# Two attention blocks on 16 images: row-sum reciprocals without transfers, and keys stacked in two halves

**Profiler page.** One profiled execution on the slowest core, in us unless ns is written; L12 is line 12 of the kernel. 1 busy time (PEld: TensorE's weight loads), 2 busy tenths in 40 slices (PEclk: granted clock), 3 DMA queues, 4 the chain that ended last, 5 costly groups with the idle time before them and its releaser, 6 DMA issues.

```text
span 1822.1 us, 25657 instructions
## 1 busy us (share of the span) xinstructions
PE 1641.6 (90%) x9319; PEld 1082.2 (59%) x9319; DVE 1133.0 (62%) x1897; ACT 1076.8 (59%) x1825; POOL 1096.0 (60%) x503
## 2 busy tenths in 40 slices
PE   3889798989989898998989899998989999889978
PEld 1334365656656665665666566665656666556647
DVE  2666575756767675766767566676756666676232
ACT  1245465656656565665656566565656666556734
POOL 1077676665757666575766657477655747765720
PEclk8598899999999999999999999999999999999989
DMA  6131304140321414032140404114040411300000
GB/s 189 58 70 65 76 19 115 38 122 24 100 58 36 117 36 122 24 111 49 35 127 26 122 25 118 46 42 116 25 122 25 124 39 46 101 24 13 13 12 18
DMA packets 65837, 120.63 MB, mean 66 GB/s; under 512 B 26032, under 2 KB 26672, under 8 KB 65712
## 3 DMA queue, kind: packets, MB, share of 16 engines
q1 hardware_dynamic: 65712, 118.99, 23.3%
HBM read 76.22 MB, written 42.21 MB: 65 GB/s over the span
## 4 chain that ended last, share of the span: by engine, by line
PE 72%; DMA 11%; SPq 5%; DVE 5%; issue 3%; ACT 3%; POOL 0%; ACTq 0%; POOLq 0%; DVEq 0%
PE bank L906 13%; PE acc L846 12%; PE scores L885 11%; PE scores L828 10%; DMA k_stack<-parts_dram 9%; PE scores L872 5%; PE acc L911 3%; PE bank L911 3%; PE scores L864 3%; PE scores L865 3%; PE scores L866 3%; DVE halfmax L711 3%; SPq L432 2%; PE bank L933 2%; PE bank L915 2%
## 5 line engine op out<-in xcount | busy, mean ns | idle before, releaser
L517 POOL TENSOR_TENSOR sum<-sum,probs 128x1024 f32<-128x1024 f32 x448 | 1048.7, 2373 | 467.8 <-PE acc L846 425.0
L711 DVE TENSOR_REDUCE halfmax<-bank 128x1 f32<-128x512 f32 x1024 | 679.6, 686 | 363.7 <-PE bank L906 358.1
L553 ACT ACTIVATE probs<-scores 128x512 f32<-128x512 f32 x896 | 519.3, 600 | 458.2 <-PE scores L828 453.5
L906 PE MATMUL bank<-k_stack,q_stack 96*128 96x512 f32 x1024 | 457.3, 465 | 133.1 <-DMA k_stack<-parts_dram 104.7
L828 PE MATMUL scores<-q_stack,k_stack 97*128 97x512 f32 x1024 | 443.9, 446 | 2.3 <-DMA q_stack<-neg 2.3
L906 PEld LDWEIGHTS bank<-k_stack,q_stack 96*128 96x128 f32 x1024 | 198.4, 198 | 302.6 <-issue 179.8
L885 PEld LDWEIGHTS scores<-v,turned 128*128 128x128 f32 x1952 | 253.8, 192 | 36.9 <-ACT turned L573 17.1
L885 PE MATMUL scores<-v,turned 128*128 128x128 f32 x1952 | 260.7, 277 | 4.6 <-ACT turned L573 3.5
L846 PE MATMUL acc<-probs,v 128*32 128x512 f32 x1792 | 236.6, 642 | 0.0
L828 PEld LDWEIGHTS scores<-q_stack,k_stack 97*128 97x128 f32 x1024 | 197.0, 194 | 62.7 <-issue 37.8
L753 DVE TENSOR_REDUCE negmax<-scores 128x1 f32<-128x1024 f32 x128 | 156.5, 1222 | 59.8 <-PE scores L866 59.5
(11 more groups left out here) (86 smaller groups left out, 1318.9 us busy)
## 6 DMA issues: line engine op xcount, KB each, us to landing
q_stack<-parts_dram SPq DMA_DIRECT2D x96, 256.0 KB, 4.4
k_stack<-parts_dram SPq DMA_DIRECT2D x48, 512.0 KB, 9.4
xin<-x_dram SPq DMA_DIRECT2D x16, 512.0 KB, 3.5
x<-x_dram SPq DMA_DIRECT2D x16, 512.0 KB, 3.6
parts_dram<-q_hi SPq DMA_DIRECT2D x16, 512.0 KB, 2.6
parts_dram<-q_lo SPq DMA_DIRECT2D x16, 512.0 KB, 3.6
parts_dram<-k_hi SPq DMA_DIRECT2D x16, 512.0 KB, 2.6
parts_dram<-k_lo SPq DMA_DIRECT2D x16, 512.0 KB, 3.7
```

The source lines that it names most:

```text
L517: pool.tensor_tensor(total, total, probs[:, ring_slot(i, half, kt), 2 * two:2 * two + 2, :], ALU.add).then_inc(added[two], 1)
L553: act.activation(dst, score_bank(i, index), ACT.Exp).then_inc(exp_done, 1)
L711: dve.tensor_reduce(halfmax[:, h, t, half:half + 1], banks[p][:, :], AX.X, ALU.max).then_inc(bank_free[p][VE], 1)
L906: mm = pe.matmul(dst[:, :], qs[0:SPLIT, q_half(i, arg // FIRST), h, tile(t % 4)], ks[0:SPLIT, i % 2, h, halves(half)], start=True, stop=True)
```

**Starting point.**

- median of three runs: 1848.18 us
- profiled execution, its own time / span: 1824.1 / 1822.1 us
- TensorE busy: 1641.6 us (90%), mean granted clock 0.945
- VectorE / ScalarE / GpSimd busy: 1133.0 / 1076.8 / 1096.0 us (59 to 62%)
- k_stack reads: 48 of 512 KB: 9.4 us median from issue to landing

**Reference program.**

```python
# block 0, per image: 4 heads of 32 channels, N = 1024 positions
xn = group_norm(x, 32 groups)
q, k, v = Wq.T @ xn + bq, Wk.T @ xn + bk, Wv.T @ xn + bv
weights = softmax(q.T @ k / sqrt(128))         # per head, 1024 x 1024
x = (x + Wp.T @ (v @ weights.T) + bp) / sqrt(2)
# block 1, per image: one head of 128 channels
xn = group_norm(x, 8 groups)
q, k, v = split(qkv_w @ xn + qkv_b)
x = x + proj_w @ (v @ softmax(q.T @ k / sqrt(128)).T) + proj_b
```

**Modification.**

1. The tile `compact`, the DRAM tensor and the nine transfers per half image are gone. VectorE takes reciprocals of `rb` in place, in four pieces of 128x128, each with a gap of its own; GpSimd multiplies `mix` with `rb`, between its additions.
2. Keys are stacked in two halves with a semaphore each, and the max pieces are ordered so that the first 16 of each group of 32 read the first half only. Query stacks wait for the query parts only; the high parts are stored as soon as ScalarE has written them.
3. The gaps of many pieces are changed: 34 max pieces (27 before) are in the earlier list and 30 (37) in the later, and GpSimd's small pieces stand after other additions.

```diff
-            ("exp1", t, 0, None, first + 2, None),
+            ("exp1", t, 0, None, first + 1, None),
...
 MAX_EARLY = (
-    18, 24, 26, 28, 29, 30, 31, 32, 33, 35, 49, 50, 51, 51, 52, 54, 56, 57, 58, 61, 62, 65, 66, 67, 68, 78, 87,
+    19, 25, 27, 27, 28, 35, 36, 36, 38, 43, 44, 47, 51, 53, 53, 57, 59, 60, 64, 65, 66, 67, 67, 68, 69, 71, 76, 77,
+    78, 81, 82, 83, 86, 87,
 )
 MAX_LATE = (
-    19, 26, 27, 30, 33, 34, 35, 36, 40, 41, 42, 43, 45, 46, 46, 47, 52, 52, 54, 59, 59, 62, 64, 65, 66, 68, 69, 73,
-    74, 74, 75, 77, 79, 80, 82, 83, 85,
+    19, 24, 25, 28, 29, 30, 31, 31, 33, 34, 41, 44, 45, 47, 48, 50, 51, 54, 55, 59, 60, 62, 62, 67, 68, 69, 73, 73,
+    74, 79,
 )
...
-    ("q0", 0, 2, GAPS + 5, GAPS + 5, GAPS + 6), ("q0", 1, 2, GAPS + 6, GAPS + 6, GAPS + 6),
-    ("k0", 0, 2, GAPS + 6, GAPS + 6, GAPS + 6), ("k0", 1, 2, GAPS + 7, GAPS + 7, GAPS + 7),
-    ("v0", 0, 2, GAPS + 7, GAPS + 8, None), ("v0", 1, 2, GAPS + 16, GAPS + 17, None),
+    ("q0", 0, 2, GAPS + 5, GAPS + 5, GAPS + 5), ("q0", 1, 2, GAPS + 5, GAPS + 5, GAPS + 5),
+    ("k0", 0, 2, GAPS + 6, GAPS + 6, GAPS + 8), ("k0", 1, 2, GAPS + 7, GAPS + 7, GAPS + 8),
+    ("v0", 0, 2, GAPS + 11, GAPS + 11, None), ("v0", 1, 2, GAPS + 20, GAPS + 20, None),
...
-    ("save", 0, 0, None, 35, None), ("sums", 0, 0, 45, 45, None), ("recip", 0, 0, None, None, 51),
-    ("scale", 0, 0, None, None, 59), ("proj", 0, 0, 61, None, 61), ("stats1", 0, 0, None, None, 61),
-    ("save", 1, 0, None, GAPS + 3, None), ("sums", 1, 0, GAPS + 6, GAPS + 6, None),
-    ("recip", 1, 0, None, None, GAPS + 13), ("scale", 1, 0, None, None, GAPS + 19),
-    ("proj", 1, 0, GAPS + 20, None, GAPS + 20), ("stats1", 1, 0, None, None, GAPS + 22),
+    ("save", 0, 0, None, 34, None), ("sums", 0, 0, 45, 45, None), ("recip", (0, 0), 0, None, None, 49),
+    ("recip", (0, 1), 0, None, None, 52), ("recip", (0, 2), 0, None, None, 54), ("recip", (0, 3), 0, None, None, 57),
+    ("proj", 0, 0, 61, None, 61), ("stats1", 0, 0, None, None, 62), ("save", 1, 0, None, GAPS + 2, None),
+    ("sums", 1, 0, GAPS + 7, GAPS + 7, None), ("recip", (1, 0), 0, None, None, GAPS + 10),
+    ("recip", (1, 1), 0, None, None, GAPS + 11), ("recip", (1, 2), 0, None, None, GAPS + 15),
+    ("recip", (1, 3), 0, None, None, GAPS + 15), ("proj", 1, 0, GAPS + 19, None, GAPS + 19),
...
+ADD_THEN = {
+    2: (("scale", 1, -1),), 4: (("form", 0, 0),), 6: (("rstd", 1, -1),), 20: (("rstd", 0, 2), ("scale", 0, 0),),
+}
...
+        def max_of(n):
+            return n // FIRST * 4 + n // 4 % 4, n // 16 % 2, n % 4
...
                 for n, which in enumerate(("q0", "k0")):
+                    sp.wait_ge(hi_done[0], 4 * i + 2 * n + 2)
+                    sp.dma_start(parts_dram[2 * n], part[2 * n][:, :].bitcast(F32)).then_inc(parts_out[n], 16)
                     for piece in [(which, h, i) for h in range(2)]:
                         sp.wait_ge(bank_free[bank_of(piece)][VE], given_back(piece))
-                    for k in (2 * n, 2 * n + 1):
-                        sp.dma_start(parts_dram[k], part[k][:, :].bitcast(F32)).then_inc(parts_out, 16)
+                    sp.dma_start(parts_dram[2 * n + 1], part[2 * n + 1][:, :].bitcast(F32)).then_inc(parts_out[n], 16)
...
-            def stack_keys(i):
+            def stack_keys(i, half):
+                sp.wait_ge(parts_out[1], 32 * (i + 1))
                 for group, k in enumerate((2, 2, 3)):
-                    sp.dma_start(ks[DH * group:DH * (group + 1), i % 2, :, :].bitcast(F32),
-                                 parts_dram[k].rearrange("(h r) n -> r h n", h=HEADS)).then_inc(stacked_k, 16)
+                    sp.dma_start(ks[DH * group:DH * (group + 1), i % 2, :, halves(half)].bitcast(F32),
+                                 parts_dram[k][:, halves(half)].rearrange("(h r) n -> r h n", h=HEADS)).then_inc(
+                                     stacked_k[half], 16)
...
                     put_parts(i + 1)
-                if i:
-                    turn_sums(i - 1, 1)
-                if has0(i + 1):
                     stack_queries(i + 1, 0)
-                    stack_keys(i + 1)
-                if i:
-                    spread_reciprocals(i - 1, 1)
+                    stack_keys(i + 1, 0)
+                    stack_keys(i + 1, 1)
...
+            def scale(half, i):
+                pool.wait_ge(recip_done, 4 * (2 * i + half + 1))
+                pool.wait_ge(saved, 2 * i + half + 1)
+                pool.tensor_tensor(mix[:, halves(half)], mix[:, halves(half)], rb[:, halves(half)],
+                                   ALU.mult).then_inc(scaled, 1)
...
-            def recip(half, i):
-                dve.wait_ge(sums_in, 16 * HEADS * (2 * i + half + 1))
-                dve.reciprocal(compact[:, half, :], compact[:, half, :]).then_inc(recip_done, 1)
-
-            def scale(half, i):
...
+            def recip(half, quarter, i):
+                if quarter == 0:
+                    piece = ("sums", half, i)
+                    dve.wait_ge(bank_free[bank_of(piece)][SC], given_back(piece))
+                cut = rb[:, HALF * half + C * quarter:HALF * half + C * (quarter + 1)]
+                dve.reciprocal(cut, cut).then_inc(recip_done, 1)
...
-                    t, half, h = arg // 8, arg // 4 % 2, arg % 4
+                    t, half, h = max_of(arg)
                     if arg % FIRST == 0:
                         pe.wait_ge(stacked_q[arg // FIRST], 16 * STACK_DMAS * (i + 1))
-                        pe.wait_ge(stacked_k, 16 * STACK_DMAS * (i + 1))
+                    if arg in (0, FIRST // 2):
+                        pe.wait_ge(stacked_k[half], 16 * STACK_DMAS * (i + 1))
```

More of the change, by code:

```diff
@@ L64 @@
 BLOCK1 = [(p[0], p[1], -1) + p[3:] for t in range(KT) for p in tile_pieces(t, TILE_FIRST + TILE_GAPS * t)] + [
-    ("out", 0, -1, GAPS + 14, None, GAPS + 14), ("out", 1, -1, GAPS + 41, None, GAPS + 41),
+    ("out", 0, -1, GAPS + 13, None, GAPS + 13), ("out", 1, -1, GAPS + 42, None, GAPS + 43),
 ]
@@ L87 @@
 NEXT0 = [
-    ("stats0", 0, 2, None, None, 43), ("mean0", 0, 2, 45, None, 45), ("var0", 0, 2, 51, None, 51),
-    ("affine0", 0, 2, None, None, 62), ("norm0", 0, 2, None, GAPS + 1, None),
-    ("q0", 0, 2, GAPS + 5, GAPS + 5, GAPS + 6), ("q0", 1, 2, GAPS + 6, GAPS + 6, GAPS + 6),
-    ("k0", 0, 2, GAPS + 6, GAPS + 6, GAPS + 6), ("k0", 1, 2, GAPS + 7, GAPS + 7, GAPS + 7),
-    ("v0", 0, 2, GAPS + 7, GAPS + 8, None), ("v0", 1, 2, GAPS + 16, GAPS + 17, None),
+    ("stats0", 0, 2, None, None, 40), ("mean0", 0, 2, 46, None, 46), ("var0", 0, 2, 49, None, 49),
@@ L93 @@
+    ("affine0", 0, 2, None, None, 61), ("norm0", 0, 2, None, GAPS + 1, None),
+    ("q0", 0, 2, GAPS + 5, GAPS + 5, GAPS + 5), ("q0", 1, 2, GAPS + 5, GAPS + 5, GAPS + 5),
+    ("k0", 0, 2, GAPS + 6, GAPS + 6, GAPS + 8), ("k0", 1, 2, GAPS + 7, GAPS + 7, GAPS + 8),
+    ("v0", 0, 2, GAPS + 11, GAPS + 11, None), ("v0", 1, 2, GAPS + 20, GAPS + 20, None),
 ]
 CHAIN = [
-    ("save", 0, 0, None, 35, None), ("sums", 0, 0, 45, 45, None), ("recip", 0, 0, None, None, 51),
-    ("scale", 0, 0, None, None, 59), ("proj", 0, 0, 61, None, 61), ("stats1", 0, 0, None, None, 61),
@@ L97 @@
-    ("save", 1, 0, None, GAPS + 3, None), ("sums", 1, 0, GAPS + 6, GAPS + 6, None),
-    ("recip", 1, 0, None, None, GAPS + 13), ("scale", 1, 0, None, None, GAPS + 19),
-    ("proj", 1, 0, GAPS + 20, None, GAPS + 20), ("stats1", 1, 0, None, None, GAPS + 22),
-    ("mean1", 0, 0, GAPS + 23, None, GAPS + 23), ("var1", 0, 0, GAPS + 25, None, GAPS + 25),
-    ("affine1", 0, 0, None, None, GAPS + 26), ("norm1", 0, 0, None, GAPS + 30, None),
-    ("q1", 0, 0, GAPS + 36, GAPS + 36, GAPS + 36), ("q1", 1, 0, GAPS + 36, GAPS + 37, GAPS + 38),
@@ L103 @@
-    ("k1", 0, 0, GAPS + 38, GAPS + 38, GAPS + 38), ("k1", 1, 0, GAPS + 38, GAPS + 38, GAPS + 39),
-    ("v1", 0, 0, GAPS + 38, GAPS + 39, None), ("v1", 1, 0, GAPS + 42, GAPS + 43, None),
+    ("save", 0, 0, None, 34, None), ("sums", 0, 0, 45, 45, None), ("recip", (0, 0), 0, None, None, 49),
+    ("recip", (0, 1), 0, None, None, 52), ("recip", (0, 2), 0, None, None, 54), ("recip", (0, 3), 0, None, None, 57),
+    ("proj", 0, 0, 61, None, 61), ("stats1", 0, 0, None, None, 62), ("save", 1, 0, None, GAPS + 2, None),
@@ new lines @@
+    ("sums", 1, 0, GAPS + 7, GAPS + 7, None), ("recip", (1, 0), 0, None, None, GAPS + 10),
+    ("recip", (1, 1), 0, None, None, GAPS + 11), ("recip", (1, 2), 0, None, None, GAPS + 15),
+    ("recip", (1, 3), 0, None, None, GAPS + 15), ("proj", 1, 0, GAPS + 19, None, GAPS + 19),
+    ("stats1", 1, 0, None, None, GAPS + 20), ("mean1", 0, 0, GAPS + 22, None, GAPS + 22),
+    ("var1", 0, 0, GAPS + 23, None, GAPS + 24), ("affine1", 0, 0, None, None, GAPS + 27),
+    ("norm1", 0, 0, None, GAPS + 31, None), ("q1", 0, 0, GAPS + 36, GAPS + 36, GAPS + 37),
@@ L105 @@
+    ("q1", 1, 0, GAPS + 36, GAPS + 36, GAPS + 37), ("k1", 0, 0, GAPS + 38, GAPS + 38, GAPS + 39),
+    ("k1", 1, 0, GAPS + 38, GAPS + 38, GAPS + 39), ("v1", 0, 0, GAPS + 40, GAPS + 40, None),
```

(52 more changed lines are left out.)

**Effect.** Faster: a run takes 8.9% less time than it did.

The changed kernel takes 1681.43 us (median of four runs, 1680.04 to 1682.4) against 1844.65 us for the kernel before (1838.9 to 1850.77 over four); the ratio is 0.9114, 95% interval 0.9079 to 0.9149. The forecast was 1743 us with a range of 1715 to 1795, so the gain came, and was larger than the range allowed. The profiled execution took 1681.49 us with a span of 1679.7 us and a mean granted clock of 0.975; the one of before took 1824.1 us at 0.945.

The account below looks back on a forecast made before the run. TensorE was taken to bound the rounds, with one hole waiting for keys. About 90 us of wait, 35 us of slow clock and 5 us of head and tail, less 25 us, gave 105 us gain: 1743 us, range 1715 to 1795.

Parts of the forecast that it names:

- wait for keys: TensorE's first max matmul of the next image waits for stacked keys; about 90 us over 15 rounds would go almost wholly.
- new waits of TensorE: Reciprocals hold up max banks and GpSimd stands still before its last piece: about 1.5 us per round, some 25 us lost.
- the slow stretch behind it: The 7 us after each TensorE wait for keys, at granted clock 0.65; about 2.4 us each comes back, 35 us in all.
- three reasons for keys some 7 us earlier: No row-sum transfers ahead of key reads, query reads before key parts are stored, half the key bytes for first 16 matmuls.
- The third: In the transfer queue, key reads no longer stand behind the row-sum transfers; part of keys some 7 us or more earlier.
- the price of the multiplication: Per half image: 2.4 us of VectorE taken away against 3.6 us of reciprocals; GpSimd gets 1.2 us.
- upper bound: Whole kernel: the most the change could gain, about 130 us, including some 5 us from head and tail.

**Why the prediction was wrong in size.**

**The main cause.** TensorE had one hole in each round, a wait for the stacked keys, with a slower clock behind it. The change ends it and lets almost nothing come in its place: between 200 and 1400 us TensorE is busy for 1194.5 of 1200 us, where it was busy for 1122.7. The wait for keys fell from 104.7 to 10.8 us, TensorE's whole idle time from 180.5 to 75.2 us, and its busy time, for the same matmuls, from 1641.6 to 1604.5 us, since the mean granted clock rose from 0.945 to 0.975. Two parts of the change are needed together for that; without either of them the rest earns little. With the keys late again (whole, and with query reads that wait for all parts) the changed kernel took 0.9796 of the time before; with early keys but the multiplication of the block's output with the reciprocals back on VectorE it took 0.9929; with both it takes 0.9114. Adding the 2.04% and the 0.71% gives 2.75%, a third of the 8.86% that the whole change earns. The new places of the many moved pieces are the third part: with early keys, the multiplication on GpSimd and the old places the kernel took 1728.78 us, 0.9425 of before.

**The step that failed.** The sum took 25 us off for new waits of TensorE and put the new places at nothing. With the old places such waits do come, 26.1 us for VectorE and GpSimd between 200 and 1450 us; with the new places they do not. The two further parts of the miss, and two steps that were wrong without moving the sum, are told below.

**Right: where the time lay.** The prediction took the wait for keys and the slow stretch behind it as the limit, some 90 us and 35 us in the 15 rounds. The traces give 93.9 us less wait, first image included, and 37.1 us less busy time.

**Right in sum, wrong in one part: what brings the keys earlier.** The prediction gave three reasons for keys some 7 us earlier. Two hold, half of the bytes ahead of the first max matmul and query reads that do not wait for the key parts: with whole keys put back the changed kernel took 1741.03 us and 2.7 us of wait came back in a round, with the wait of the query reads put back 1703.49 us and 1.4 us, with both 1791.81 us and 4.9 us. The third, that the row-sum transfers stood ahead of the reads in the queue, does not hold by itself: with these transfers taken out of the kernel before and nothing else, the time was 0.9984 of before (interval 0.9966 to 1.0003), because the query reads still waited for the last key part to be stored, 4.00 us behind its issue, which is the time that the small transfers had filled. Whether they would be in the way of the query reads that no longer wait was not tried: in the changed kernel the queue stands idle for 1.62 us ahead of the key reads, so 3.32 us of small reads would make these some 1.7 us later, by estimate.

**Wrong: the price of the multiplication.** The prediction put its move to GpSimd down as 2.4 us less of VectorE's busy time per half image (with the small reciprocal), on an engine with room, and 1.2 us more on GpSimd. Its mean of 2.03 us against a minimum of 0.68 us was in the trace before, and the prediction took the mean as the work itself. On VectorE the multiplication stands until GpSimd's run of additions has ended. There are two in a round, one per half image. In the kernel before, both came off lightly: the first half's took 1.3 us, because another piece of GpSimd broke the run just then, and the second half's 2.2 to 2.7 us, because the wait for keys had let the run end before the multiplication was due. When only the keys were brought earlier in the kernel before, by halves and without the transfers, the wait for keys fell to 1.8 us a round, the second half's multiplication took 4.2 to 5.9 us in nearly every round, and the proj matmul behind it waited up to 4.2 us for VectorE instead: 1815.21 us, a gain of 23 us where the prediction's upper bound was 130. With the multiplication put back on VectorE in the changed kernel it was the first half's that was held, 7.16 us in each round, since the new places no longer break the run there; TensorE waited up to 5.6 us for the PSUM bank of a max piece behind it, and the kernel took 1820.15 us. That is the price with these two sets of places, not with every choice of them. So the gain that was forecast from the keys was in truth a gain from the keys and from the moved multiplication.

The Trainium skill ("SBUF — State Buffer", section "SBUF: two separate sides") says that VectorE and GpSimd share one pair of SBUF ports as an exclusive lock, that a VectorE instruction with two SBUF inputs takes part in it against a GpSimd instruction that reads SBUF, and that the loser blocks for the whole instruction of the other. The trace agrees that VectorE's multiplication of two SBUF tensors is held; it differs in the length: the hold lasted not for one addition of 2.4 us but to the end of the run, 7.16 us. The one-input reciprocals, 894 to 953 ns each, show no such hold, also where they ran inside a run of seven additions (892.04 to 908.42 us in the changed kernel, three reciprocals of 0.93 to 0.94 us).

**Wrong: new waits, and places at nothing.** The prediction took 25 us off for new waits of TensorE, since each reciprocal holds up a max bank and GpSimd stands still ahead of its multiplication. In the rounds of the changed kernel there are none: between 200 and 1400 us TensorE's longest sum of waits of one kind is 2.0 us, and GpSimd's 56.9 us of standing still reach TensorE once, for 4.6 us, in the last round. With the gaps of the kernel before for all pieces that had one there, waits of the kind that was feared are there, 15.1 us for VectorE and 11.0 us for GpSimd between 200 and 1450 us, and the time is 1728.78 us, 0.9425 of before. So the new places, which the prediction gave nothing, are worth 3.1 points, some 57 us of 1844.65. Which of the many moved pieces earn it was not taken apart.

**The rest of the miss.** The sum was made from one profiled execution of 1824.1 us, and the timed runs of the kernel before were longer, 1844.65 us in the median. Among runs of the kernel before the longer ones mostly had the lower granted clock (1825.2 us at 0.945, 1842.48 us at 0.940), while all runs of the changed kernel lie within 2.4 us at 0.974 or 0.975. From 105 us forecast to 163.2 us measured, then: 25 us for waits that did not come, 12.6 us by which wait, clock and other idle time together went beyond the 130 us of the sum's upper bound (142.6 us between the two profiled executions; of the 142.4 us between their spans, 93.9 are wait for keys, 37.1 busy time and 11.4 other idle time), and 20.6 us for the shorter profiled execution (163.2 - 142.6). No trace shows where these last 20.6 us lie.

**Not tried.** The multiplication on GpSimd was not put alone into the kernel before, with its transfers; the row-sum transfers were not put back into the changed kernel; and the reciprocals in four pieces were not timed against one.

**What to carry to other kernels.**

When an in-order engine stalls at one place, ask what the stall gives the other engines time for: here it let GpSimd's additions run out, and hid a VectorE multiplication that is held by them. An instruction whose mean is several times its minimum on an engine "with room" may be a wait in disguise; look at its longest cases, and at what the other engine did until each of them ended, before its move is priced by its busy time. And a transfer that stands ahead of another in a queue costs the other nothing while that waits for something later anyway: take the wait's own semaphore apart first.

**What the runs showed of the hardware that was not expected.**

A VectorE multiplication of two SBUF tensors (128x512, float32) takes 0.68 us at its shortest and is held until a run of GpSimd additions without gaps is over: 5.83 us within a run of eight, 7.16 us within a run of five, at most 12.18 us, within a run of twelve, in the changed kernel with the multiplication on VectorE. In that kernel all 24 multiplications between 240 and 1460 us end 0.55 to 0.59 us behind the end of such a run. On GpSimd the same multiplication takes 1.26 to 1.30 us in all 32 cases.

A hole of some 5.5 us in TensorE's work costs more than itself: in the round shown before the prediction TensorE worked 3.51 of 9 us, and in the 7 us behind that the granted clock was 0.65 in the mean, so part of them went by at the lower of its two levels (1.2 of 2.4 GHz); in the kernel after, with no hole, it stays at 1.00 for a whole round of 97 us.
